# Position taps, exponentials, score banks and reads of a neighbourhood attention rearranged

**Profiler page.** The page is one execution under the profiler, slowest core; times in us unless marked ns, Lnnn a source line. Parts: engine busy times, 40 slices in busy tenths (PEclk is TensorE's granted clock), DMA queues, the critical chain, the costliest instruction groups (busy, mean ns, idle before and its releaser), DMA issues. The chain is left out here.

```text
span 1339.5 us, 48448 instructions; the slowest of 8 cores (1328.7 to 1339.5 us)
## 1 busy us (share of the span) xinstructions
PE 1232.7 (92%) x20796; PEld 888.4 (66%) x20796; DVE 1074.6 (80%) x1576; ACT 812.2 (61%) x1974; POOL 797.1 (60%) x597
## 2 busy tenths in 40 slices
PE   6999999999797999999999998998998999998876
PEld 3366645544354888888888887887887887733342
DVE  7578856645294989999999999999999999836565
ACT  0567744446326767758676676677686675464564
POOL 5032234420202889899899998999998999800000
PEclk9989999999897999999999999999999999999986
DMA  7076000000114645545455555555555555110000
GB/s 199 0 182 157 2 1 2 1 1 0 37 24 106 148 123 142 145 122 145 123 133 134 137 130 141 136 138 138 136 138 138 140 133 130 26 27 1 1 0 18
DMA packets 27421, 121.76 MB, mean 91 GB/s; under 512 B 5748, under 2 KB 12516, under 8 KB 26776
## 3 DMA queue, kind: packets, MB, share of 16 engines
q1 hardware_dynamic: 27208, 118.66, 35.4%
HBM read 104.19 MB, written 13.65 MB: 88 GB/s over the span
## 5 line engine op out<-in xcount | busy, mean ns | idle before, releaser
L1371 DVE TENSOR_TENSOR_SCAN H<-A,PS 128x454 f32<-128x454 f32 x672 | 677.6, 1077 | 20.3 <-PE PS L1115 17.5
L1305 POOL TENSOR_TENSOR H<-H,CR 128x896 f32<-128x896 f32 x336 | 645.5, 1946 | 56.3 <-DVE H L1371 52.5
L1115 PE MATMUL PS<-DGB,DUT 56*64 56x112 f32 x10752 | 621.8, 260 | 28.1 <-issue 13.8
L1115 PEld LDWEIGHTS PS<-DGB,DUT 56*64 56x64 f32 x10752 | 549.0, 131 | 102.3 <-issue 83.4
L1127 PE MATMUL PS<-H,WP 64*64 64x224 f32 x5376 | 607.2, 365 | 8.2 <-issue 7.9
L1242 ACT ACTIVATE A<-DL,Aneg 128x448 f32<-128x448 f32 x672 | 384.2, 657 | 0.5 <-issue 0.2
L1127 PEld LDWEIGHTS PS<-H,WP 64*64 64x64 f32 x5376 | 295.5, 132 | 10.8 <-issue 7.7
L1250 ACT ACTIVATE A<-H 128x4 f32<-128x4 f32 x168 | 33.6, 203 | 123.2 <-DVE H L1371 123.2
L679 DVE SCALAR_TENSOR_TENSOR LED<-Vp,WP,LED 96x448 f32<-96x448 f32 x91 | 67.3, 740 | 1.5
L574 PE MATMUL PS<-Vp,DG 96*96 96x448 f32 x154 | 66.7, 558 | 0.0
L1239 ACT ACTIVATE A<-hc 128x12 f32<-128x12 f32 x48 | 10.8, 226 | 83.2 <-DVE H L1371 55.2
(11 more groups left out here) (289 smaller groups left out, 1686.3 us busy)
## 6 DMA issues: line engine op xcount, KB each, us to landing
CR<-c_rows SPq DMA_DIRECT2D x112, 448.0 KB, 4.6
DGB<-b_diagonals SPq DMA_DIRECT2D x112, 392.0 KB
b_diagonals<-zeros SPq DMA_DIRECT2D x7, 1568.0 KB
M<-in_masks_dram SPq DMA_DIRECT2D x1, 1715.0 KB, 16.6
WP<-in_packed_dram SPq DMA_DIRECT2D x1, 1562.0 KB, 17.5
XPF<-in_x_dram SPq DMA_DIRECT2D x1, 1176.0 KB, 10.7
xg_save<-XG SPq DMA_DIRECT2D x1, 1176.0 KB, 5.6
XG_again<-xg_save SPq DMA_DIRECT2D x1, 1176.0 KB, 7.3
```

The lines of the kernel that those rows point to most:

```text
L1115: ins = pe.matmul(b_pair(n, pair, side(h))[:, :, FIRST + TB * i:FIRST + TB * i + TB], DUT[r, KS * (z % 2) + k, at_t, :], DG[r, n // GROUP ...
L1305: pool.tensor_tensor(h, h, CR[:, g % N_ROWS, :, HT * half:HT * half + HT], ALU.mult).then_inc(c_up, 1)
L1371: dve.tensor_tensor_scan(h[:, s], a[:, s], flat[:, base(n, pair):base(n, pair) + 2 * SEG], 0.0, ALU.mult, ALU.add).then_inc(scanned, 1)
```

**Starting point.**

| | before |
|---|---|
| time, two runs | 1341.46 and 1345.46 us, median 1343.46 us |
| the profiled execution | 1341.31 us, span of its slowest core 1339.5 us |
| spans of the eight cores | 1328.7 to 1339.5 us |
| busy over the span | PE 92%, DVE 80%, ACT 61%, POOL 60% |
| maxima of the first attention, first and last start | 70.2 and 167.0 us (84 of them) |
| maxima of the dilated attention, first and last start | 178.5 and 295.7 us (108 of them) |
| busy in 70 to 170 us (first attention) | PE 93.49, DVE 82.58, ACT 72.62, POOL 27.07 us |
| busy in 240 to 270 us (dilated) | PE 30.00, DVE 20.34, ACT 13.93, POOL 12.07 us |

**Task.**

```python
lepe = _dw(qkv[:, 2 * c:], lepe_w, lepe_b, 2)          # 5 x 5, depthwise
r = jnp.transpose(qkv.reshape(b, 3, HEADS, hd, h, w), (1, 0, 2, 4, 5, 3))
q, k, v = (r[0], r[1] * scaling, r[2])
v = _na(q, k, v, 7, 1)                                 # first attention
v = _na(q, k, v, 9, 6)                                 # dilated attention
res = jnp.transpose(v, (0, 1, 4, 2, 3)).reshape(b, c, h, w) + lepe
x = x + _conv1x1(res, op_w, op_b)

def _na(q, k, v, kern, dil):
    attn = jnp.einsum('bnhwc,bnhxwyc->bnhwxy', q, kn)   # kn, vn: the neighbours of each pixel
    a = jax.nn.softmax(attn, over the neighbours)
    return jnp.einsum('bnhwxy,bnhxwyc->bnhwc', a, vn)
```

**Modification.** Of the position taps VectorE now does 12 in the dilated attention and TensorE 6. VectorE's taps, in both attentions, each cover two row blocks (16 rows, the last 8), and in the dilated one they are spread over 32 rounds instead of 28. In the dilated attention the exponentials of a round stand ahead of ScalarE's two copies, and the scores rotate over four PSUM banks. In both attentions the read of tile n-3 stands in round n between the second and third maximum, where the read of tile n-2 stood at the end of round n. The joins come later, and the padded images are cleared at their borders alone.

```diff
--- before.py
+++ after.py
@@ -35,7 +35,8 @@
 DT_ROWS = 2 * NS + DR + 1
 
 POS_PE = (5, 6, 7, 8)
-LEPE_FIRST, LEPE_SECOND = 7, 7
+LEPE_FIRST, LEPE_SECOND = 7, 12
+PAIRS = (NCH + 1) // 2
 LEPE_ROUNDS = 25 - LEPE_FIRST - LEPE_SECOND
 LEPE_PE = LEPE_FIRST + LEPE_SECOND
 DWA_PE = tuple(range(4, 9))
@@ -289,8 +290,15 @@
                     for tap in POS_PE:
                         pool.tensor_scalar(posD[:, tap, :], w("ident", 0, 96)[0:96, :], w("pos_w", tap, tap + 1), None,
                                            ALU.mult).then_inc(ready, 1)
-                    for t in (Q, Kp, Vp, V1):
-                        pool.memset(t[:, :], 0.0).then_inc(ready, 1)
+                    for t in (Q, V1):
+                        t3 = t[:, :].rearrange("c (h w) -> c h w", w=QW)
+                        pool.memset(t3[:, HW:QW, :], 0.0)
+                        pool.memset(t3[:, 0:HW, HW:QW], 0.0).then_inc(ready, 1)
+                    for t3 in (Kp3, Vp3):
+                        pool.memset(t3[:, 0:PAD, :], 0.0)
+                        pool.memset(t3[:, PAD + HW:PW, :], 0.0)
+                        pool.memset(t3[:, PAD:PAD + HW, 0:PAD], 0.0)
+                        pool.memset(t3[:, PAD:PAD + HW, PAD + HW:PW], 0.0).then_inc(ready, 1)
 
                 @block.tensor
                 def _(pe):
@@ -411,7 +419,7 @@
 
             def score(n, h):
 
-                return PS[0:NQ, h, 0:NK]
+                return PS[0:NQ, h if which == 1 else (0, 1, 2, 6)[(HEADS * n + h) % 4], 0:NK]
 
             def turned(h, k, piece):
 
@@ -443,7 +451,7 @@
 
                     return range(total * n // span, total * (n + 1) // span) if n < span else range(0)
 
-                taps, first_tap, ahead = (LEPE_FIRST, 0, 0) if which == 1 else (LEPE_SECOND, LEPE_FIRST, 8)
+                taps, first_tap, ahead = (LEPE_FIRST, 0, 0) if which == 1 else (LEPE_SECOND, LEPE_FIRST, 4)
 
                 TILES_A_ROW = 5
 
@@ -454,14 +462,15 @@
                     return range(LEPE_ROUNDS * i + lo, LEPE_ROUNDS * i + hi) if i < NCH else range(0)
 
                 def tapped_rows(i, tap):
-                    return image_rows(Vp3, i, tap)
+                    r, q = 16 * i + PAD - 2 + tap // 5, PAD - 2 + tap % 5
+                    return Vp3[:, r:r + min(16, HW - 16 * i), q:q + HW]
 
                 def image_rows(t3, i, tap):
                     r, q = 8 * i + PAD - 2 + tap // 5, PAD - 2 + tap % 5
                     return t3[:, r:r + 8, q:q + HW]
 
                 def row_block(t, i):
-                    return t[:, 8 * HW * i:8 * HW * (i + 1)].rearrange("c (h w) -> c h w", w=HW)
+                    return t[:, 16 * HW * i:min(16 * HW * (i + 1), L)].rearrange("c (h w) -> c h w", w=HW)
 
                 if which == 1:
                     @block.sync
@@ -519,7 +528,7 @@
                     def scores(n):
                         pe.wait_ge(placed, n + 1)
                         for h in range(HEADS):
-                            at_least(pe, exped, 3 * (n - 1) + h + 1)
+                            at_least(pe, exped, HEADS * n + h + 1 - (HEADS if which == 1 else 4))
                             pe.matmul(score(n, h), identb[0:NQ, 0:NQ], mask[:, n * NK:(n + 1) * NK], start=True, stop=False)
                         for h in range(HEADS):
                             pe.matmul(score(n, h), QC[n % 3][head(h), :], window(Kp3, Kp, 1, n)[head(h)], start=False,
@@ -623,15 +632,11 @@
                         nc.scalar.activation(RT[n % 2][:, :], turned_r(), ACT.Copy).then_inc(r_kept, 1)
 
                     for n in range(T + 2):
-                        if which == 2 and 1 <= n <= T:
-                            keep(n - 1)
-                        if which == 2 and n >= 2:
-                            keep_r(n - 2)
                         if n < T:
                             exponentials(n)
-                        if which == 1 and 1 <= n <= T:
+                        if 1 <= n <= T:
                             keep(n - 1)
-                        if which == 1 and n >= 2:
+                        if n >= 2:
                             keep_r(n - 2)
 
                 @block.vector
@@ -683,7 +688,7 @@
 
                         o = LED[:, 8 * HW * i:8 * HW * (i + 1)]
                         dve.wait_ge(convolved, i + 1)
-                        dve.wait_ge(tapped, taps * (i + 1))
+                        dve.wait_ge(tapped, taps * (i // 2 + 1))
                         dve.tensor_tensor(o, PS[0:96, 4 + i % 2, 0:CH], o, ALU.add).then_inc(joined, 1)
 
                     for n in range(T + 2):
@@ -692,16 +697,20 @@
                                 maximum(n, h)
                                 if h == 0 and n >= 1:
                                     invert(n - 1)
+                                if h == 1 and n >= 3:
+                                    read(n - 3)
                         elif n == T:
                             invert(n - 1)
                         if which == 1 and 0 <= n - 1 < T:
                             keep_values(n - 1)
-                        for u in due(NCH * taps, n, T - ahead):
+                        for u in due(PAIRS * taps, n, T - ahead):
                             tap(u)
-                        if n >= 2:
-                            read(n - 2)
-                        if which == 2 and n % TILES_A_ROW == TILES_A_ROW - 1:
-                            join(n // TILES_A_ROW)
+                        if n >= T:
+                            for m in range(n - 3, n - 2) if n == T else (T - 2, T - 1):
+                                read(m)
+                        for i in range(NCH if which == 2 else 0):
+                            if n == min(TILES_A_ROW * i + 8, T + 1):
+                                join(i)
 
 
         def l0_tail(X, Q, Kp, Vp, V1, RES3, LE):
```

**Forecast.** The prediction took TensorE, then a ring through VectorE's read, to bound the dilated attention, and TensorE to limit the first attention. 1343.5 us less 5 and less 4 gave about 1334 us, range 1321 to 1343.

**Outcome.** The kernel now needs 1.3% more time.

The changed kernel takes 1364.44 us (median of 11 runs) against 1344.75 us (10 runs): slower by the ratio 1.0134, 95% interval 1.0095 to 1.0173. The forecast was 1334 us, range 1321 to 1343. Some executions of every kernel here, the one before too, are a few per cent longer with one die at a lower clock; the ratios leave those out, the medians hold them. The profiled execution took 1363.31 us, its slowest core (core 6) 1361.4 us. In all eleven executions every core's mean granted clock was 0.94 or less; in the profile of before the eight cores had 0.963 to 0.969.

A forecast was written before the change was run, and what follows sets the result against it.

The forecast's parts named there:

- TensorE's taps bind the stage: Dilated attention: TensorE never idles; five of eleven taps away leaves 84 of 154 passes, about 30 us less TensorE time.
- The sum: Whole kernel: 1343.5 us less 5 for the dilated and 4 for the first attention, about 1334 us.
- A new ring closes: Dilated attention: mix waits for a read behind two maxima; 2.8 us a tile, 3.7 with two taps in a round.
- The ring and two long taps of VectorE in one round: Dilated attention: mean about 3.25 us for 24 tiles, 3.0 for the rest; roughly 5 us saved of 117.
- VectorE's own share: Dilated attention: a long tap takes about 1.2 us on VectorE; its tap time grows from 36 to some 52 us.
- The first attention gains 4 us: First attention: the moved read no longer delays maxima behind ScalarE's copy; limit 6.5 us, 4 taken.
- The strongest other way: Attention rounds: long taps and joins delay the maxima; tile 3.7 us, kernel about 1352 us; no chance of its own.

**Why the prediction was wrong.**

The main cause of the outcome: in the dilated attention TensorE was granted half its clock (0.50, which is 1.2 GHz, instead of 2.4 GHz) on all eight cores, beginning 9 to 45 us into the stage and lasting to its end. The stage went from 122 us to 138 to 152 us. With two matmuls added in each round whose results nobody reads (the filler), the same kernel kept the clock at 1.00, the stage took 111.5 us, and the kernel was 1.0% faster than the one before (ratio 0.990, 0.985 to 0.996) instead of 1.3% slower. What brought the clock down is the work taken off TensorE: with 11 position taps there again and all else as changed it held, and with the taps alone moved and the old order kept it fell on seven of eight cores.

Point by point:

- *TensorE's taps bind the stage; five of eleven taken away are 30 us of its time.* The binding was right: with the tap counts and the reads put back, the stage stood at 122.5 us with TensorE busy 30.00 of 30 us. **The step that failed is the price of what is left.** The sum took every pass of a tap (one matmul of 448 columns) at the duration that it had before, 558 ns. Behind the fall of the clock a pass takes 998 ns, and on the slowest core 84 passes cost 68.9 us where 154 had cost 66.7. No term of the sum, and neither end of its range, had the clock in it.
- *A new ring closes: TensorE's mix waits for the read of the tile before, which now stands behind two maxima.* Right in mechanism: the mix waited up to 1.0 us in a round. With 11 taps on TensorE the moved read made the stage 135.0 us, and with the read put back as well 122.5, so its place costs 12.5 us there. With six taps it costs less: the first 14 tiles took 2.83 us each at full clock on the changed kernel, and 2.66 us with the reads put back.
- *The ring and two long taps of VectorE in one round hold a tile at 3.25 us in 24 of 36 tiles; 5 us saved.* Mis-sized. At full clock a tile took 2.83 us over the first 14 tiles, and 2.99 us over 35 tiles with the filler, so the stage is worth 10 us at full clock with the filler in it, not 5. VectorE's own share was well estimated: 1.16 us for the long tap against 1.2, and 50 us for all its taps in the stage against 52.
- *The first attention gains 4 us.* Mis-sized as well: where the clock was 1.00 both times it went from about 94.5 to about 93.5 us. The read waited less for ScalarE's copy (11.2 us of such waits on core 4, now none among the largest), but the maxima waited for the scores instead: 13.4 us before, 19.3 us after. Where the stage begins at half clock, nothing was gained (96.8 to 97.2 us before, 96.8 and 97.2 us after), and core 6, which began with 20 us of it instead of 10, took 101.0 us. One core of the kernel with the filler did so too (101.2 us), whose first attention is the changed one as well; whether the new order has a part in it isn't shown.
- *The strongest other way: long taps and joins stretch the tile to 3.7 us, 1352 us.* The side was named, with another mechanism and a smaller loss; it had no chance of its own, since the 2% stood for slower by over 2%. That the move stayed within 2%, to which the forecast gave 95%, was luck: on the core that set the time the stage took 39 us more than with the clock held by the filler, 2.9% of the kernel, and the change came to 1.3% because the stage at full clock and all behind the attention had become shorter.

What could have been read beforehand: the clock is not 1.00 throughout in the kernel before either. On five of its eight cores it stood at 0.50 in the first 10 us of the first attention. Core 4, the columns being the stretch, busy us (instructions) of PE, PEld, DVE, ACT and POOL, the granted clock, DMA share and GB/s:

```profile
72.20:82.20 10.00, 9.96 (x61) 7.17 (x62) 6.89 (x16) 5.34 (x17) 4.54 (x7) 0.50 0.83 208
...
90.00:160.00 70.00, 66.82 (x809) 46.92 (x807) 59.58 (x179) 52.65 (x182) 18.73 (x60) 1.00 0.44 103
```

So the clock moves within this kernel, and its price could have been a term of the range. That it would fall in the dilated attention does not follow from these rows: behind its return the clock held with TensorE busy 66.82 of 70 us. The Trainium skill, in TensorE: Matmul & The Clock Gate, section "What's actually happening", has the rule beside this: "the default state is throttled, and activity releases the throttle." The page's two levels, 1.2 and 2.4 GHz, are those of this trace. The release agrees in the first attention, where the clock came back after 10 us of a busy TensorE (the row of 72 to 82 us). In the dilated attention it does not: from 220 to 300 us TensorE is recorded busy 80.00 of 80 us on core 4 of the changed kernel, and the clock stays at 0.50.

Still open: what it is in TensorE's work that holds the clock or gives it back. Open as well: all that lies behind the attention took about 1030 us with six taps on TensorE (1027.3 to 1033.7 in the changed kernel, 1025.1 to 1035.0 with the filler), against 1032.1 to 1038.9 before. No experiment was made on these 5 us. The clock's records, added up, have 79 to 85 us at 0.50 there before and 68 to 78 us after, so a part of them may be clock too.

**What to carry to other kernels.**

Work taken off a saturated TensorE is worth its time only as long as the clock is still granted. Read the granted clock by stage, core by core, before a pass is priced, and after any change that takes work off TensorE; a busy share near 100% can be the same engine at half speed, and a wait of TensorE is not needed for the fall. Where a stage loses the clock, try a few matmuls that nobody reads in places where TensorE waits anyway: here 0.4 us a round made the stage 27 to 40 us shorter. And when a consumer's instruction is moved within its engine's round, look who waits for it in that same round: a read behind two maxima cost 12.5 us while TensorE was the bottleneck.

**What the runs showed of the hardware.**

- The clock fell without any long pause of TensorE: on core 4 of the changed kernel the longest wait of its matmuls ahead of the fall was 0.97 us, and with the taps alone moved core 0 waited once, for 0.2 us. And idle time alone does not order the kernels. The kernel with 11 taps and the moved reads was busy 27.49 of 30 us and kept 1.00; the one with the taps alone moved was busy 7.73 of 8 us on core 0 just ahead of its fall. What decides it isn't settled by these runs.
- Once fallen in the dilated attention, the clock didn't come back within the stage on any core of any kernel; where it fell ahead of the last few us, that was 70 to 148 us at 0.50, 80.00 of 80 us recorded busy on core 4 of the changed kernel. It was at 1.00 again in the stage behind (core 4, from 316 us). In the first attention it did come back, after 10 us at 0.50 with TensorE busy 9.96 of 10 us (core 4 of the kernel before).
- One program can go either way: with the taps alone moved, seven cores fell and one didn't, a difference of 34 to 40 us between cores that do the same work.
- A tile does not take twice its time at half clock: it went from 2.83 to 4.32 us, a factor of 1.53. At full clock TensorE was busy 27.83 of 32 us, an estimated 2.46 us of a tile, and at half clock all of the 4.32 us. So one part is TensorE's waits, which vanish, and its busy time itself grew by an estimated factor of 1.76.
